# A bilinear-interaction recommender: top outputs in whole runs, one transpose per burst, planned accumulations, a column-tiled last layer

## What was changed

An output of the first two dense layers is made in one run of four matmuls, where it was two runs of two with other steps between them; it stands ahead of the fourth step after a burst (before, each half stood ahead of the third). At most one transpose of embeddings is placed at a burst, ahead of the burst's sums; before, one could stand ahead and one behind. As before, a transpose that the steps cannot do without stands between steps. ScalarE's sums of a cross product are placed by the host's simulation, as the transposes are; before, each stood at the step after its product. The last layer writes the block's outputs 128 columns at a time into four column tiles, on partitions 0, 32, 64 and 96, and they leave in four transfers. `PARTS`, by which an output could be cut in columns, is 1 everywhere.

```diff
 DENSE_ROWS = 28
 MLPS = H1 // P + H2 // P + 1
 
-HALVES = [(o, h) for o in range(MLPS) for h in range(1 if o == MLPS - 1 else 2)]
+PARTS = [1] * BLOCKS
+PIECES = [[(o, h) for o in range(MLPS) for h in range(1 if o == MLPS - 1 else PARTS[t])] for t in range(BLOCKS)]
+
+TOPS = [sum(len(PIECES[v]) for v in range(t)) for t in range(BLOCKS + 1)]
+FIRST_LAYER = [TOPS[t] + H1 // P * PARTS[t] for t in range(BLOCKS)]
 
...
         if g + 1 < BLOCKS * PAIRS:
             land(g + 1)
 
+    def sum_up(where, most):
+        nonlocal act
+        while to_sum and (len(to_sum) > most or max(act, to_sum[0][2]) < pe):
+            t, k, done = to_sum.pop(0)
+            act = max(act, done + 0.1) + 0.245 * ACT_SEGS
+            acc_done.append(act)
+            sums.setdefault(where, []).append((t, k))
+
     land(0)
     for t in range(BLOCKS):
         here = []
         order.append(here)
-        near, far, todo = 0, 0, list(HALVES) if t else []
+        near, far, todo = 0, 0, list(PIECES[t - 1]) if t else []
         crossed = t == 0
         last, since = {}, -9
 
-        def flush(where):
-            nonlocal pe
-            if todo and todo[0][1] == 1:
-                halves.setdefault(where, []).append(todo.pop(0))
-                pe += 1.706 * WIDE[t - 1] / BANK + 0.2
-
         def may_turn():
             g = len(turned)
-            if g >= BLOCKS * PAIRS or todo and todo[0][1] == 1:
+            if g >= BLOCKS * PAIRS:
                 return False
             if g // PAIRS == t:
-                return pe > landed[g] + 3
+                return pe > landed[g] + 1
             n = g % PAIRS
             free = near > OWN_AT[0] if n < KEPT else near == NEARS or near > NEAR.index((n, PAIRS - 1)) \
                 if n < PAIRS - 1 else False
             return g // PAIRS == t + 1 and free and (n < KEPT or far >= (n - KEPT + 1) * SUBS[t]) \
-                and len(here) > last.get(n, 0) + 3 and pe > landed[g] + 3
+                and len(here) > last.get(n, 0) + 3 and pe > landed[g] + 1
 
         for i in range(STEPS[t]):
             ready = len(turned) - t * PAIRS
@@ -152,15 +159,16 @@
             due = far * (NEARS - 7) < (near - 7) * CROSSES[t]
             while not (can_near or can_far) or not can_near and near < NEARS \
                     and (near < 7 or pe > landed[len(turned)] + 1):
-                flush((t, i, 0))
-                turn((t, i, 1))
+                turn((t, i, 0))
                 ready += 1
                 can_near = near < NEARS and ready > GROUP[near]
                 can_far = far < CROSSES[t] and ready > KEPT + far // SUBS[t]
             since += 1
-            if since == 3 and crossed and todo:
-                halves.setdefault((t, i, 2), []).append(todo.pop(0))
-                pe += 1.706 * WIDE[t - 1] / BANK + 0.4
+            sum_up((t, i), CSLOTS)
+            if since == 4 and crossed and todo:
+                pieces.setdefault((t, i, 1), []).append(todo.pop(0))
+                pe += 3.412 * WIDE[t - 1] / PARTS[t - 1] / BANK + 0.4
+                act = max(act, pe) + 0.2 + WIDE[t - 1] / PARTS[t - 1] / 1200
             u = len(left_done)
             if u >= RING:
                 pe = max(pe, left_done[u - RING])
@@ -179,15 +187,15 @@
                 last[KEPT + far // SUBS[t]] = i
                 far += 1
                 pe += 0.853
+                sum_up((t, i), CSLOTS - 1)
                 k = len(acc_done)
                 if waiting == CSLOTS:
                     dve += waiting * reduce
                     waiting = 0
-                if k >= CSLOTS:
-                    dve = max(dve, acc_done[k - CSLOTS])
+                if k:
+                    dve = max(dve, acc_done[-1] if len(to_sum) == CSLOTS - 1 else 0)
                 dve = max(dve, pe + 0.2) + 1.22
-                act = max(act, dve + 0.1) + 0.25 * ACT_SEGS
-                acc_done.append(act)
+                to_sum.append((t, far - 1, dve))
                 left_done.append(dve)
                 waiting += 1
             if here[-1] < NEARS:
@@ -199,19 +207,20 @@
             dve += waiting * reduce
             waiting = 0
             if may_turn():
-                turn((t, i, 3))
+                turn((t, i, 2))
+            if b == 0:
+                sum_up((t, i), 0)
             pe += 1.706 * WIDE[t if b else max(t - 1, 0)] / BANK + 0.38
             if not crossed:
-                cross[t, i, 4] = True
+                cross[t, i, 3] = True
                 crossed = True
                 pe += 0.7
-            elif may_turn():
-                turn((t, i, 4))
         assert not todo, (t, todo)
-    return order, turns, halves, cross
-
-
...
 
         def y(t):
 
-            return h1[0:1, 0:WIDE[t]]
+            return h1[0:32 * SUBS[t] - 31, 0:P]
+
+        def part(t, h, cols):
+            n = WIDE[t] // PARTS[t]
+            return cols[:, h * n:(h + 1) * n]
+
+        def made(t, o):
+
+            return side[:, 0:WIDE[t] // PARTS[t]] if o < MLPS - 1 else side[0:32 * SUBS[t] - 31, 0:P]
 
         def tail_bank(j):
...
             def result(t):
-                sp.wait_ge(mlp_taken, t * MLPS + MLPS)
-                sp.dma_start(out[:, FROM[t]:FROM[t] + WIDE[t]], y(t)).then_inc(y_out, 16)
+                sp.wait_ge(mlp_taken, TOPS[t + 1])
+                for s in range(SUBS[t]):
+                    c = FROM[t] + s * P
+                    sp.dma_start(out[:, c:c + P], h1[32 * s:32 * s + 1, 0:P]).then_inc(y_out, 16)
 
             sp.dma_start(idx[:, 0:early], ids[:, 0:early]).then_inc(idx_in[0], 16)
...
                                         start=(c == 0), stop=(c == H1 // P - 1))
 
-            def layer3(t, c, bank):
-                return nc.tensor.matmul(bank[0:1, :], w3[:, c:c + 1], h2(t, c),
-                                        start=(c == 0), stop=(c == H2 // P - 1))
-
-            def top(t, o, half):
-                bank = side[:, 0:WIDE[t]]
-                if half == 0:
-                    side_free()
-                    if o >= 1:
-                        pe.wait_ge(mlp_taken, t * MLPS + o)
-                for c in (2 * half, 2 * half + 1):
-                    if o < H1 // P:
-                        last = layer1(t, o, c, bank)
-                    elif o < MLPS - 1:
-                        last = layer2(t, o - H1 // P, c, bank)
-                    else:
-                        last = layer3(t, c, bank)
-                if half == 1 or o == MLPS - 1:
-                    last.then_inc(mlp_out, 1)
+            def layer3(t):
+                for c in range(H2 // P):
+                    for s in range(SUBS[t]):
+                        last = nc.tensor.matmul(side[32 * s:32 * s + 1, 0:P], w3[:, c:c + 1],
+                                                h2(t, c)[:, s * P:(s + 1) * P],
+                                                start=(c == 0), stop=(c == H2 // P - 1))
+                return last
+
+            def top(t, o, h):
+                side_free()
+                bank = side[:, 0:WIDE[t] // PARTS[t]]
+                if o == H1 // P and h == 0:
+                    pe.wait_ge(mlp_taken, FIRST_LAYER[t])
+                if o == MLPS - 1:
+                    pe.wait_ge(mlp_taken, TOPS[t + 1] - 1)
+                    last = layer3(t)
+                else:
+                    for c in range(H1 // P):
+                        last = layer1(t, o, c, bank, h) if o < H1 // P else layer2(t, o - H1 // P, c, bank, h)
+                last.then_inc(mlp_out, 1)
 
             def finish(t):
                 for j in range(H1 // P):
@@ -585,17 +605,15 @@
                             last.then_inc(mlp_out, 1)
                 for j in range(H2 // P):
                     for c in range(H1 // P):
-                        pe.wait_ge(mlp_taken, t * MLPS + c + 1)
+                        pe.wait_ge(mlp_taken, TOPS[t] + c + 1)
                         last = layer2(t, j, c, tail_bank(4 + j))
                     last.then_inc(mlp_out, 1)
-                for c in range(H2 // P):
-                    pe.wait_ge(mlp_taken, t * MLPS + H1 // P + c + 1)
-                    last = layer3(t, c, side[:, 0:WIDE[t]])
-                last.then_inc(mlp_out, 1)
+                pe.wait_ge(mlp_taken, TOPS[t + 1] - 1)
+                layer3(t).then_inc(mlp_out, 1)
 
             def serve(place):
-                for o, half in HALF_AT.get(place, []):
-                    top(place[0] - 1, o, half)
+                for o, h in PIECE_AT.get(place, []):
+                    top(place[0] - 1, o, h)
                 for g in TURN_AT.get(place, []):
                     turn(g)
                 if place in CROSS_AT:
@@ -604,7 +622,7 @@
             pe.wait_ge(consts_in, 32)
             for t in range(BLOCKS):
                 for i, k in enumerate(ORDER[t]):
-                    for place in range(3):
+                    for place in range(2):
                         serve((t, i, place))
                     if k >= NEARS:
...
@@ -612,21 +630,18 @@
```

(100 more changed lines are left out.)

## The computation

```python
e = jnp.stack([tbl_0[ids[:, 0]], ..., tbl_31[ids[:, 31]]], axis=1)   # 2048 x 32 x 64
idx_i, idx_j = np.triu_indices(32, k=1)
left = jnp.einsum('bpd,pde->bpe', e[:, idx_i, :], L0_rec_W)            # L0_rec_W: 496 x 64 x 64
z = jnp.sum(left * e[:, idx_j, :], axis=-1)                            # 2048 x 496
h = jnp.concatenate([z, dense_ctx], axis=1)                            # 2048 x 512
h = jnp.maximum(h @ W_top1 + b_top1, 0.0)                              # W_top1: 512 x 512
h = jnp.maximum(h @ W_top2 + b_top2, 0.0)                              # W_top2: 512 x 256
y = h @ W_top3                                                         # W_top3: 256 x 1
```

## Baseline

| | |
|---|---|
| time, median of 3 runs | 845.38 us (844.44 to 846.03) |
| profiled execution | 844.41 us |
| its span | 842.6 us |
| TensorE busy | 791.4 us, 94% |
| VectorE busy | 667.9 us, 79% |
| ScalarE busy | 543.2 us, 64% |
| GpSimd busy | 483.5 us, 57% |
| chain that ended last | PE 67%, ACT 10%, issue 9%, DVE 8%, POOL 5% |

### Its profile

One profiled execution on the slowest core, in us unless ns is written; L12 is line 12 of the kernel. 1 busy time (PEld: TensorE's weight loads), 2 busy tenths in 40 slices (PEclk: granted clock), 3 DMA queues, 4 the chain that ended last, 5 costly groups with the idle time before them and its releaser, 6 DMA issues.

```text
span 842.6 us, 15377 instructions
## 1 busy us (share of the span) xinstructions
PE 791.4 (94%) x4452; PEld 305.1 (36%) x4452; DVE 667.9 (79%) x765; ACT 543.2 (64%) x3991; POOL 483.5 (57%) x516
## 2 busy tenths in 40 slices
PE   2878889999999999999999999999999999999998
PEld 1455334443433333333333333333333333332333
DVE  1667587889967788999886878889986888989950
ACT  1546293777746677777756767767764776767853
POOL 6677777777777777777777777760477710000000
PEclk9999899999999999999999999999999999999999
DMA  5751211111122121121121121111022110001000
GB/s 145 228 196 35 46 46 26 46 28 48 28 53 53 27 51 28 28 53 29 28 52 52 27 53 28 28 26 27 13 53 53 28 33 2 0 2 28 1 1 1
DMA packets 27263, 36.40 MB, mean 43 GB/s; under 512 B 10581, under 2 KB 13815, under 8 KB 27050
## 3 DMA queue, kind: packets, MB, share of 16 engines
q0 software_dynamic: 16384, 16.81, 8.8%
q1 hardware_dynamic: 10506, 18.50, 7.6%
q10 hardware_dynamic: 288, 0.10, 0.1%
HBM read 26.97 MB, written 0.01 MB: 32 GB/s over the span
## 4 chain that ended last, share of the span: by engine, by line
PE 67%; ACT 10%; issue 9%; DVE 8%; POOL 5%; DMA 1%; DVEq 0%; POOLq 0%; ACTq 0%
PE left L489 22%; PE left L503 15%; PE z_sum L520 12%; ACT cprods L649 8%; PE side L544 6%; DVE prods L746 4%; PE side L467 4%; POOL kept L432 3%; DVE cprods L755 3%; PE side L548 3%; PE left L480 2%; PE left L544 2%; POOL raw L432 2%; DVE cz L770 1%; PE side L553 1%
## 5 line engine op out<-in xcount | busy, mean ns | idle before, releaser
L649 ACT ACTIVATE cprods<-cprods 128x64 f32<-128x64 f32 x1920 | 460.3, 242 | 105.0 <-DVE cprods L755 104.9
L432 POOL DMA_INDIRECT raw<-in_tbl,idx x384 | 362.4, 944 | 153.5 <-issue 113.4
L746 DVE TENSOR_TENSOR prods<-left,x 128x1024 f32<-128x1024 f32 (+2 forms) x360 | 352.8, 1004 | 76.9 <-PE left L490 64.6
L649 ACT ACTIVATION_READ_ACCUMULATOR cprods<-cprods 128x1 f32 x1920 | 360.2, 188 | 0.0
L489 PE MATMUL left<-x,w 64*128 64x512 f32 (+2 forms) x720 | 311.2, 532 | 5.9 <-DVE cprods L755 4.5
L490 PE MATMUL left<-x,w 64*128 64x512 f32 (+2 forms) x720 | 311.3, 533 | 0.0
L755 DVE TENSOR_TENSOR cprods<-left,kept 128x1024 f32<-128x1024 f32 x192 | 233.8, 1219 | 63.9 <-PE left L504 57.5
L503 PE MATMUL left<-w,x 64*128 64x512 f32 x384 | 208.0, 624 | 8.2 <-DVE prods L746 3.8
L504 PE MATMUL left<-w,x 64*128 64x512 f32 x384 | 208.6, 626 | 0.0
L489 PEld LDWEIGHTS left<-x,w 64*128 64x128 f32 x720 | 118.4, 189 | 170.4 <-issue 78.4
L520 PE MATMUL z_sum<-prods,sel 128*32 128x512 f32 (+2 forms) x1520 | 151.4, 516 | 0.0
(11 more groups left out here) (37 smaller groups left out, 271.6 us busy)
## 6 DMA issues: line engine op xcount, KB each, us to landing
raw<-in_tbl,idx POOLq DMA_INDIRECT x384
mixed<-x SPq DMA_DIRECT2D x48, 128.0 KB
kept<-in_tbl,idx POOLq DMA_INDIRECT x128, 2.4
w<-in_w_pairs SPq DMA_DIRECT2D x2, 896.0 KB, 4.9
mixed<-x SPq DMA_DIRECT2D x16, 96.0 KB
w<-in_w_pairs SPq DMA_DIRECT2D x2, 640.0 KB, 3.7
w<-in_w_pairs SPq DMA_DIRECT2D x1, 1024.0 KB
w<-in_w_top SPq DMA_DIRECT2D x1, 1024.0 KB
```

The lines of the kernel that those rows point to most:

```text
L432: pool.indirect_dma_start(rows, None, tables[2 * n + h], bass.IndirectOffsetOnAxis(ap=idx[:, i:i + 1], axis=0),).then_inc(landed, 16)
L649: last = nc.scalar.activation(one, one, ACT.Copy, accum_out=cz[:, c:c + 1])
L746: nc.vector.tensor_tensor(prods_both(q, wide), left_both(u, wide), by, ALU.mult).then_inc(prods_ready, 1)
```

## Forecast, written ahead of the run

TensorE was taken to bound the kernel. Savings of 9.6 + 3.5 + 1.7 + 2 = 16.8 us, less 4 to 5 given back, left about 12 us and 833 us, 8 times in 10 between 822 and 845.

## Timing with the edit

Change in run time: -2.6%.

The changed kernel takes 823.49 us (823.29 to 824.22) against 845.28 us (844.44 to 846.03) before: a ratio of 0.9744, with a 95% interval of 0.9727 to 0.9761. That is 21.8 us less, near the low end of the range, where 12 us less was forecast. The profiled execution took 823.4 us; its span is 821.6 us, 21.0 us shorter than before.

What follows compares the result with a forecast made beforehand.

Steps and rivals of the forecast that it cites:

- TensorE bounds the kernel: Wherever the change acts: between 550 and 700 us TensorE is busy 146.12 of 150 us, VectorE 125.78, ScalarE 101.25.
- The wait for the bank: ScalarE's accumulations, once 5.88 us of the chain: an order letting transposes' copies pass saves 2 us in all.
- 24 departures at 0.4 us, 9.6 us: Four blocks cut six outputs each in two; whole runs save TensorE 24 departures from the products, 9.6 us.
- 4 to 5 us given back to VectorE: A whole output holds TensorE about 3.8 us, longer than three buffers feed VectorE; 4 to 5 us of savings are lost.
- The last layer, 3.5 us in the blocks and 1.7 us in the tail: Four column tiles save 3.5 us over blocks 1 to 3; in the tail 1.4 us, and ScalarE's shorter last copy 0.3.

## Looking back

### Why the prediction was right in direction and short in size

The forecast was 833 us from 845; 823.5 came. The main cause of the gain is not one that it priced. TensorE no longer stands still for its single bank for transposes and outputs. In blocks 2 to 4 of the batch (from the first product of block 2 to the last of block 4), which ran at full clock in both kernels, its listed waits for ScalarE to copy that bank out came to 10.4 us before and to none after; its idle time there fell by 9.0 us, of the 13.9 us by which these blocks became shorter.

Two parts of the change take these waits away, and each alone leaves some of them. With one transpose per burst, ahead of the sums, as the only change (and with its shorter margin after a gather), 7.8 us of them were left in blocks 2 to 4; the kernel took 836.6 us, 8.4 us less, and TensorE's time from the start of a burst's sums to its next piece of work fell, over all bursts, from 154.4 to 145.3 us, with the whole change to 144.9. (Its executions differed in clock, 0.992 to 0.998; the one at 0.992 took 839.25 us, where the kernel before took 845.3 at 0.992, so about 6 us are free of the clock.) With whole outputs as the only change 3.6 us of the waits were left, but the kernel took 846.1 us. The rest of the gain is the last layer, 2.5 us in blocks 2 to 4, fewer departures of TensorE from the products (to sums, transposes or outputs), and a clock that does not fall, an estimated 5 to 6 us in blocks 0 and 1 and the tail. These parts depend on each other and do not add up from single runs.

**TensorE bounds the kernel: held.** Of the 21.0 us by which the span shrank, 13.9 lie in blocks 2 to 4, where TensorE was the full engine before and is busy 149.5 of 150 us after.

**The wait for the bank: missed.** The prediction had read from the chain that ScalarE's accumulations held things up for 5.88 us once and gave their new order 2 us. The reading was right; the price and the cure were not. What waited behind the accumulations was the copy of a transpose, and behind the copy TensorE's second transpose of the same burst. That stretch of the kernel before ends with it:

```profile
601.64 0.63 PE L467 MATMUL side<-ident,raw 128*128 128x128 f32 x4 [0.91 <-ACT x L635]
```

The kernel before has eight such waits, 8.0 us in all. The change helps by not asking for the bank a second time, and by not holding it between the halves of an output. With ScalarE's sums put back to their old order the changed kernel took 826.6 us, 3.1 us more, but its blocks 2 to 4 took 559.7 us against 560.0: at full clock the order is worth nothing there, and the 3.1 us go with executions at a clock of 0.994 to 0.998 instead of 0.999 to 1.000. Whether the order keeps the clock up, and what it would do in the kernel before by itself, is open.

**24 departures at 0.4 us, 9.6 us: near in price, wrong in what follows.** With 16 departures put back into the changed kernel, by cutting its outputs in two again, the execution at nearly full clock took 829.9 us, 6.4 us more, 0.4 us each; in blocks 2 to 4, at full clock, 14 of them cost 4.8 us, 0.34 us each. In the order of work 22 go away net (134 instead of 156): visits to outputs fall by 23, as one visit had held two halves, and the transposes' places shift too. And whole outputs as the only change gave nothing in the time (846.1 us, ratio 1.0003) and 2.9 us in blocks 2 to 4: runs of products grew there by 8.4 us. The Trainium skill, TensorEngine Tiling (Array Packing), section Key Properties, says that changing the tiling mode drains TensorE; the trace agrees, with 0.62 us for the first pass of products after a visit where the next takes 0.42.

**4 to 5 us given back to VectorE: right in kind, and it hangs on the place.** After a visit TensorE makes products at 0.85 us a step and VectorE, with 1.22 us a step and 0.54 us for its part of a cross product's sum, falls behind until the three buffers are full; a visit in the middle lets it catch up. The chain of waits of the changed kernel shows a burst without one (L508 is a line of products of the changed kernel, L757 and L766 are VectorE's multiplications, L781 its part of the sums):

```profile
560.40 0.42 PE left L508
...
560.85 0.05 DVE prods L757
560.90 1.06 issue
561.96 0.24 DVE prods L757
...
563.09 0.21 DVE cprods L766
...
565.35 0.21 DVE cprods L766
...
566.49 1.22 DVE prods L757
567.71 0.77 DVE cz L781 x2
```

From 560.8 us on VectorE sets the pace. By the timeline, a run of seven product steps without a departure takes 1.18 us longer than seven times 0.853 us in the kernel before, 0.2 us of it the first pass. Cut by a half output into two and five steps it takes 0.21 + 0.47 us longer. An output in two halves gave that relief to two bursts, a whole one gives it to one, and the burst left uncut takes about 0.5 us longer, with the first pass that it saves already counted. At the fourth step (three and four steps, 0.22 + 0.33 us) less is lost; that the buffers are fuller when TensorE leaves there is the likely reason. Putting the outputs of the changed kernel back to the third step took 827.7 us, 4.2 us more, 3.2 us at full clock. Net of this, runs of products took 3.5 us more in blocks 2 to 4 while 15 first passes of 0.2 us went away, so by this count 6.5 us were given back there, an estimate.

**The last layer, 3.5 us in the blocks and 1.7 us in the tail: the first nearly held, the second did not.** The forecast's own figures (1.81 less 0.45 us, for two blocks and three quarters) give 3.7 us, and four tiles took 0.66 us, not 0.45. With the layer in one tile and one transfer again, the changed kernel took 828.2 us, 4.75 us more; the outputs of blocks 2 to 4 took 3.3 us more, these blocks 2.5 us. In the tail the matmuls took 0.66 instead of 1.82 us and the copy 0.27 instead of 0.57. But the new last layer starts only when both of its inputs are there, 0.78 us after the matmuls before it, and four transfers take 1.11 us to issue where one took 0.24. The old last layer began before its second input was there. Old tails with the clock up took 31.8 us, the new one 32.0: nothing gained. (With one tile and the later start the tail takes 32.7 us, its fall of the clock taken off, so the tiles win 0.7 us and the later start loses them again.)

**The clock: no term at all.** The kernel before ran at a mean granted clock of 0.990 to 0.996, the changed one at 0.999 to 1.000. The busy time by stretch of the kernel before shows TensorE at half clock, 1.2 of 2.4 GHz, in block 1 (the last three columns are the granted clock, the DMA share and GB/s):

```profile
88.00:92.00 4.00, 3.26 (x32) 1.51 (x28) 3.73 (x5) 1.77 (x6) 2.96 (x4) 1.00 0.41 95
92.00:96.00 4.00, 2.09 (x9) 1.47 (x9) 0.07 (x1) 0.48 (x1) 2.90 (x4) 0.68 0.12 25
96.00:100.00 4.00, 4.00 (x20) 1.12 (x24) 1.77 (x2) 0.00 (x0) 3.09 (x4) 0.50 0.11 25
```

Ahead of the fall TensorE stood 2.09 us for a gather. The three transposes behind that wait already take 0.86 us, where the three ahead of it took 0.55:

```profile
90.71 0.55 PE L467 MATMUL side<-ident,raw 128*128 128x128 f32 x3
93.34 0.86 PE L467 MATMUL side<-ident,raw 128*128 128x128 f32 x3 [2.09 <-DMA raw<-in_tbl,idx]
```

In the changed kernel the wait for the gather at this point is 0.99 us, and the clock stays up; that the shorter wait is the reason is not shown. What a fall costs is read from executions of one kernel that differ in clock alone: with whole outputs alone, 851.5 us at 0.982 and 844.2 at 0.992; with halves in the changed kernel, 835.0 at 0.991 and 829.9 at 0.999. That is 0.63 to 0.73 us for each 0.001, so the 0.008 between the profiled executions of the two kernels (0.992 and 1.000) are, as an estimate, 5 to 6 us of the 21.8. The falls of the kernel before lie in block 1 and in the tail. The Trainium skill, TensorE: Matmul & The Clock Gate, section Part 1, says that the throttled state is the default and activity releases it; the falls after idle agree with it. Why the same idle of 1.87 us in the tail brings a fall in one kernel and not in another was not settled; that the changed kernel's clock stayed up was luck as far as the forecast goes.

So the step that failed is the sum: it had no term for the waits for the bank (10.4 us in blocks 2 to 4, where idle time fell by 9.0 us) and none for the clock (5 to 6 us), gave ScalarE's order 2 us that blocks 2 to 4 do not show and the tail 1.7 us that did not come, and took the departures as a gain by themselves. That the time still fell inside the stated range owes something to terms that it did not have.

### What to carry to other kernels

When two engines hand one buffer to and fro, look in the order of work for places where the first asks for it twice in quick succession, and at how much other work stands ahead of the second engine's part; asking once per round can be worth more than a faster round. Before counting a saved switch as time saved, see what the slower partner did during it: whole runs paid more where they stood one product step later. And compare the granted clock of the executions before explaining the last half per cent.

### What was not expected of the hardware

Short waits of TensorE can cost more than their length: after 2.09 us of idle it ran at half clock for about 6.6 of the 8 us from 92 to 100 us (granted clock 0.68 and 0.50 in the two halves), though the same wait does not bring a fall every time. Such falls came in every profiled execution but that of the changed kernel, at up to four places, and the executions of one kernel, whole outputs alone, differed by 7.3 us (844.2 at a clock of 0.992, 851.5 at 0.982). Two parts of a change can also be worth far more together than apart: one transpose per burst gave 3.2 us in blocks 2 to 4 and whole outputs 2.9 us, and both with the fourth step and ScalarE's new order (the changed kernel with the last layer in one tile) 11.4 us, and of the 10.4 us of waits for the bank the first left 7.8, the second 3.6, and both none.
